# The mix's bias row is added in the first pass, and the last pass gets a new order on GpSimd and ScalarE and two banks more

### What is the reference?

```python
# x: [10000, 512] float32, 2500 edges src -> dst
xn = layernorm(x)
x = x + gnn(xn, src, dst) + mix(xn)       # gnn: 3 layers, each normed to rows of length 1
x = x + ffn(layernorm(x))                 # 8 experts, the best 2 of them weighted

# the end of a gnn layer
rst = relu(rst); h = rst / max(sqrt(sum(rst * rst)), 1e-12)

# mix: features of the fourth degree of q and k, 8 heads of 64
out = (phi_q @ kv) / (phi_q @ ksum + 1e-6)
return out @ Wp + bp                      # bp is the bias row that the change moves
```

### Which lines change?

In the first pass GpSimd adds the row `bp` to x, in place, behind the norm, and the sum is stored to a new DRAM buffer `xb`; x of the next group is loaded once these stores have landed. In the last pass `xin` is loaded from `xb`, and the bias product is gone from TensorE, with the copy and the subtraction that prepared its row. `b_mix` and `b_w2` get two banks each. GpSimd does `floor` and `rnorm` at the head of a step rather than behind `shift`, and ScalarE does `y` ahead of `h`.

```diff
 # build_pass_a, sync
+            (the loads of k.bias and k.bp stand ahead of those of the edges)
             def body(g):
+                sp.wait_ge(xb_done, J * (g + 1))
+                alone(sp, w.sp_waited)
+                for i in range(2):
+                    store_pair(sp, k.xb, x, g, 2 * i, xb_out)
                 sp.wait_ge(xn_done, J * (g + 1))
                 alone(sp, w.sp_waited)
-                if not is_last(g):
-
-                    load_group(sp, x, arg["x"], g + 1, x_in)
-
                 for i in range(2):
                     store_pair(sp, k.hs[0], xn, g, 2 * i, xn_out)
+                if not is_last(g):
+                    sp.wait_ge(xb_out, 64 * (g + 1))
+                    alone(sp, w.sp_waited)
+                    load_group(sp, x, arg["x"], g + 1, x_in)
+
...
 # build_pass_a, gpsimd
+            def add_row(g):
+                for j in range(J):
+                    pool.wait_ge(xn_done, J * g + j + 1)
+                    alone(pool, w.pool_waited)
+                    pool.tensor_tensor(x[:, j, :], x[:, j, :], k.bp[0:PT, :], ALU.add).then_inc(xb_done, 1)
...
                 if not is_last(g):
                     rstds(g + 1)
+                    add_row(g + 1)
...
 # build_pass_d
-        b_ty, b_tq, b_mix, b_ts, b_w1, b_w2 = (w.ps(n) for n in ("b_ty", "b_tq", "b_mix", "b_ts", "b_w1", "b_w2"))
+        b_ty, b_tq, b_ts, b_w1 = (w.ps(n) for n in ("b_ty", "b_tq", "b_ts", "b_w1"))
+        b_mix, b_w2 = ([w.ps(f"{n}{i}") for i in range(2)] for n in ("b_mix", "b_w2"))
...
 # sync (and the same in the first loads)
-                    load_pair(sp, xin, arg["x"], group(n, jn) + 1, jn - 1, x_in[jn // 2])
+                    load_pair(sp, xin, k.xb, group(n, jn) + 1, jn - 1, x_in[jn // 2])
...
 # gpsimd
             def body(s, j):
+                n, jn = s + 2, (j + 2) % J
+                if ok(n):
+                    pool.wait_ge(ss_done, n + 1)
+                    ... floor, rnorm
                 n, r = s - 1, slot2(j - 1)
                 if ok(n):
                     ... var, rstd, product, shift
-                n, jn = s + 2, (j + 2) % J
-                if ok(n):
-                    ... floor, rnorm
...
 # tensor
-                    need(pe, x2_done, s)
-                    pe.matmul(b_mix[0:PT, :], one[:, :], bp[:, :], start=True, stop=False)
+                    need(pe, x2_done, s - 1)
...
-                    need(pe, res_done, n)
+                    need(pe, res_done, n - 1)
...
 # scalar
-            act.activation(bp[:, :], k.bp[:, :], ACT.Copy).then_inc(w_hi, 1)
...
-                n, jn = s + 2, (j + 2) % J
-                if ok(n):
-                    ... h, behind rnorm_done
                 n, jn = s - 1, (j - 1) % J
                 if ok(n):
                     ... y, behind shift_done
+                n, jn = s + 2, (j + 2) % J
+                if ok(n):
+                    ... h, behind rnorm_done
```

More of the change, by code:

```diff
@@ L250, in build_pass_a @@
             "gz_done", "half_done", "phi_done", "ph_hi", "ph_lo", "kacc_done", "acc_done", "p1_done"))
-        xn_out = w.sem("xn_out")
+        xn_out, xb_done, xb_out = w.sem("xn_out"), w.sem("xb_done"), w.sem("xb_out")
         p_out = [w.sem(f"p_out{i}") for i in range(2)]
@@ L306, in _ @@
                                      arg[f"L0_mix_{z}G{m + 1}"]).then_inc(g_in, 16)
+            for l in range(3):
+                sp.dma_start(k.bias[:, l, :], arg["L0_gnn_b"][l:l + 1, :].partition_broadcast(P)).then_inc(rows_in, 16)
+            sp.dma_start(k.bp[:, :], arg["L0_mix_bp"].rearrange("(o n) -> o n", o=1).partition_broadcast(P)).then_inc(rows_in, 16)
             sp.dma_start(k.drow[0:PT, 0:E].bitcast(I32), arg["dst"].rearrange("(o e) -> o e", o=1).partition_broadcast(PT)).then_inc(edges_in, 16)
@@ L314, in _ @@
             wt.load(sp, 2)
-            for l in range(3):
-                sp.dma_start(k.bias[:, l, :], arg["L0_gnn_b"][l:l + 1, :].partition_broadcast(P)).then_inc(rows_in, 16)
-            sp.dma_start(k.bp[:, :], arg["L0_mix_bp"].rearrange("(o n) -> o n", o=1).partition_broadcast(P)).then_inc(rows_in, 16)
             def body(g):
+                sp.wait_ge(xb_done, J * (g + 1))
+                alone(sp, w.sp_waited)
+                for i in range(2):
+                    store_pair(sp, k.xb, x, g, 2 * i, xb_out)
                 sp.wait_ge(xn_done, J * (g + 1))
                 alone(sp, w.sp_waited)
-                if not is_last(g):
-                    load_group(sp, x, arg["x"], g + 1, x_in)
                 for i in range(2):
                     store_pair(sp, k.hs[0], xn, g, 2 * i, xn_out)
+                if not is_last(g):
+                    sp.wait_ge(xb_out, 64 * (g + 1))
+                    alone(sp, w.sp_waited)
+                    load_group(sp, x, arg["x"], g + 1, x_in)
                 for i in range(2):
@@ L339, in _ @@
             sp.wait_ge(xn_out, 64 * G)
+            sp.wait_ge(xb_out, 64 * G)
             for i in range(2):
@@ L384, in _ @@
             rstds(0)
+            pool.wait_ge(rows_in, 64)
+            add_row(0)
             groups(pool, body)
@@ L1055, in build_pass_d @@
         b1_raw, b1 = w.sb("b1_raw", [P, FG]), w.sb("b1", [P, FG], F32R)
-        bp = w.sb("bp", [P, D], F32R)
         one_raw, one = w.sb("one_raw", [P, PT]), w.sb("one", [P, PT], F32R)
@@ L1112, in _ @@
                 load_pair(sp, qin, k.phi_q, 0, 2 * i, q_in[i])
-                load_pair(sp, xin, arg["x"], 0, 2 * i, x_in[i])
+                load_pair(sp, xin, k.xb, 0, 2 * i, x_in[i])
             sp.wait_ge(zeroed, 4)
@@ L1162, in body @@
             def body(s, j):
+                n, jn = s + 2, (j + 2) % J
+                if ok(n):
+                    pool.wait_ge(ss_done, n + 1)
+                    alone(pool, w.pool_waited)
+                    pool.tensor_scalar(floor[:, jn:jn + 1], ss[:, jn:jn + 1], NORM_EPS2, None, ALU.max).then_inc(floor_done, 1)
+                    pool.wait_ge(floor_done, n + 1)
+                    pool.tensor_tensor(rnorm[:, jn:jn + 1], floor[:, jn:jn + 1], k.minus_half[0:PT, 0:1], ALU.pow).then_inc(rnorm_done, 1)
                 n, r = s - 1, slot2(j - 1)
@@ L1214, in body @@
                     mm.then_inc(tq_full, 1)
-                if isinstance(s, int) and s == 0:
-                    pe.wait_ge(w_lo, 1)
                 if ok(s):
                     pe.wait_ge(tq_lo, s + 1)
-                    need(pe, x2_done, s)
-                    pe.matmul(b_mix[0:PT, :], one[:, :], bp[:, :], start=True, stop=False)
+                    need(pe, x2_done, s - 1)
                     for c in range(C):
                         part = slice(c * PT, (c + 1) * PT)
-                        mm = three(pe, b_mix[0:PT, :], qt[0][:, j % 2, part], qt[1][:, j % 2, part], m_hi[:, c, :], m_lo[:, c, :], False, c == C - 1)
+                        mm = three(pe, b_mix[j % 2][0:PT, :], qt[0][:, j % 2, part], qt[1][:, j % 2, part], m_hi[:, c, :], m_lo[:, c, :], c == 0, c == C - 1)
                     mm.then_inc(mix_full, 1)
@@ L1229, in body @@
                     if isinstance(s, int) and s == U:
-                        pe.wait_ge(w_lo, 5)
+                        pe.wait_ge(w_lo, 4)
                     pe.wait_ge(ts_lo, 2 * (n + 1))
-                    need(pe, res_done, n)
+                    need(pe, res_done, n - 1)
                     for c in range(HC):
                         part = slice(c * PT, (c + 1) * PT)
-                        three(pe, b_w2[0:PT, :], st[:, part], st_lo[:, part], w2[:, c, :], w2_lo[:, c, :], c == 0, False)
-                    mm = pe.matmul(b_w2[0:PT, :], st[:, HC * PT:(HC + 1) * PT], w2[:, HC, :], start=False, stop=True)
+                        three(pe, b_w2[j % 2][0:PT, :], st[:, part], st_lo[:, part], w2[:, c, :], w2_lo[:, c, :], c == 0, False)
+                    mm = pe.matmul(b_w2[j % 2][0:PT, :], st[:, HC * PT:(HC + 1) * PT], w2[:, HC, :], start=False, stop=True)
                     mm.then_inc(out_full, 1)
@@ L1255, in body @@
                 if isinstance(s, int) and s == 2:
-                    pe.wait_ge(w_lo, 3)
+                    pe.wait_ge(w_lo, 2)
                 n = s - 2
@@ L1303, in body @@
                     act.activation(qt[0][:, slot2(j + 1), :], b_tq[:, 0:C * PT], ACT.Copy).then_inc(tq_hi, 1)
-                n, jn = s + 2, (j + 2) % J
-                if ok(n):
-                    act.wait_ge(rnorm_done, n + 1)
-                    need(act, xh_done, n - 1)
-                    act.activation(h[:, jn % 2, :], pin[:, jn, :], ACT.Relu, scale=rnorm[:, jn:jn + 1]).then_inc(h_done, 1)
                 n, jn = s - 1, (j - 1) % J
@@ L1316, in body @@
                                    scale=rstd[:, jn % 2:jn % 2 + 1]).then_inc(y_done, 1)
+                n, jn = s + 2, (j + 2) % J
+                if ok(n):
+                    act.wait_ge(rnorm_done, n + 1)
+                    need(act, xh_done, n - 1)
```

(13 more changed lines are left out.)

### Where does the old version spend its time?

The page is one execution under the profiler, slowest core; times in us unless marked ns, Lnnn a source line. Parts: engine busy times, 40 slices in busy tenths (PEclk is TensorE's granted clock), DMA queues, the critical chain, the costliest instruction groups (busy, mean ns, idle before and its releaser), DMA issues. The chain is left out here.

```text
span 2766.0 us, 46813 instructions
## 1 busy us (share of the span) xinstructions
PE 2542.7 (92%) x13418; PEld 2126.4 (77%) x13418; DVE 1648.2 (60%) x3948; ACT 1066.9 (39%) x2080; POOL 1207.3 (44%) x1584
## 2 busy tenths in 40 slices
PE   6999999999999999959799976999776999999997
PEld 5888888888888888847688865888665777777876
DVE  4554545545455454436455654555556888888886
ACT  2233232322323223224344433444335555555552
POOL 3443343433434335327222273222466656666561
PEclk9999999999999999979899988999898999999999
DMA  5223221232212321156677765777555444444431
GB/s 141 60 60 102 69 67 59 63 100 71 63 59 67 96 74 59 45 137 103 204 237 239 223 135 130 242 238 237 154 92 151 118 135 122 123 135 124 126 121 52
DMA packets 147023, 334.19 MB, mean 121 GB/s; under 512 B 61815, under 2 KB 61879, under 8 KB 144191
## 3 DMA queue, kind: packets, MB, share of 16 engines
q1 hardware_dynamic: 107264, 302.24, 36.1%
q0 software_dynamic: 39680, 31.02, 6.4%
HBM read 153.69 MB, written 179.25 MB: 120 GB/s over the span
## 5 line engine op out<-in xcount | busy, mean ns | idle before, releaser
L558 DVE SCALAR_TENSOR_TENSOR a_ztl<-a_ring,a_zb,a_zth 128x500 fp32r<-128x500 f32 x160 | 116.5, 738 | 348.6 <-ACT a_zth L471 348.6
L87 PE MATMUL l_pp<-w_self_h,l_hth 128*125 128x512 f32 x640 | 266.9, 417 | 0.6 <-DVE l_htl L870 0.5
L89 PE MATMUL a_ring<-a_xth,a_w_lo 128*128 128x500 f32 x640 | 254.3, 397 | 0.0
L87 PE MATMUL a_ring<-a_xth,a_w_hi 128*128 128x500 f32 x640 | 249.6, 390 | 4.2 <-issue 4.2
L89 PE MATMUL l_pp<-w_self_h,l_htl 128*125 128x512 f32 x640 | 253.5, 396 | 0.0
L88 PE MATMUL l_pp<-w_self_l,l_hth 128*125 128x512 f32 x640 | 252.8, 395 | 0.0
L88 PE MATMUL a_ring<-a_xtl,a_w_hi 128*128 128x500 f32 x640 | 249.3, 390 | 0.0
L493 ACT ACTIVATE a_gz<-a_ring 125x256 f32<-125x256 f32 x320 | 122.1, 382 | 302.0 <-PE a_ring L89 301.3
L875 DVE TENSOR_TENSOR l_pout<-l_pp,bias 125x512 f32<-125x512 f32 x160 | 110.6, 691 | 213.8 <-PE l_pp L89 213.8
L887 ACT ACTIVATE l_h<-l_pin,l_rnorm 125x512 f32<-125x512 f32 x160 | 115.8, 724 | 264.6 <-POOL l_rnorm L850 264.5
L848 POOL TENSOR_SCALAR l_floor<-l_ss 125x1 f32<-125x1 f32 x160 | 38.0, 238 | 395.6 <-DVE l_junk L862 395.6
(11 more groups left out here) (234 smaller groups left out, 7517.5 us busy)
## 6 DMA issues: line engine op xcount, KB each, us to landing
l_pin<-kept_p SPq DMA_DIRECT2D x80, 448.0 KB
kept_h<-l_h SPq DMA_DIRECT2D x80, 448.0 KB
kept_p<-l_pout SPq DMA_DIRECT2D x80, 448.0 KB
a_x<-in_x SPq DMA_DIRECT2D x20, 896.0 KB
kept_h<-a_xn SPq DMA_DIRECT2D x40, 448.0 KB
kept_p<-a_pout SPq DMA_DIRECT2D x40, 448.0 KB
kept_phi_q<-a_phq SPq DMA_DIRECT2D x40, 448.0 KB
d_pin<-kept_p SPq DMA_DIRECT2D x40, 448.0 KB
```

The lines of the kernel that those rows point to most:

```text
L87: pe.matmul(out, a_hi, b_hi, start=first, stop=False)
L89: return pe.matmul(out, a_lo, b_hi, start=False, stop=last)
L558: dve.scalar_tensor_tensor(zt[1][:, m, :], ring[m][:, 0:GT], zb[:, i, m:m + 1], zt[0][:, m, :].bitcast(F32), ALU.add, ALU.subtract).then_i ...
```

### How fast was the old version?

| what | value |
|---|---|
| time, median of 3 runs | 2769.01 us |
| the profiled execution, and its span | 2768.24 us, 2766.0 us |
| granted TensorE clock over the span | 0.968 of full speed |
| last pass, stretch 2150 to 2700 us | TensorE busy 522.01 us, VectorE 469.61, ScalarE 313.25, GpSimd 336.59; clock 1.00 |
| tile steps in that stretch | 68 to 69 |
| GpSimd addition of 125x512 in it | 1.3 us |
| the bias product into `b_mix` | 69 matmuls, 476 ns each as recorded, overlapping their neighbours |
| first pass, stretch 0 to 1100 us | TensorE busy 1071.64 us, VectorE 560.09, GpSimd 444.00; clock 1.00 |
| DMA while a group's phi_q, x and normed rows move (1 MB each) | 212 to 285 GB/s |
| period of a group in the first pass | 57.5 us (x loads issued at 382.8 and 440.3 us) |

### Faster or slower?

Run time went up by 4.3%.

The changed kernel takes 2886.66 us (median of 4 runs, 2884.46 to 2891.62) against 2769.43 us before: ratio 1.0426, 95% interval 1.0408 to 1.0444, slower. The profiled execution has a span of 2884.9 us at a mean granted clock of 0.943 (before 2766.0 us, 0.968).

What follows compares the result with a forecast made beforehand. The prediction took VectorE to become the bound of the last pass. From 2769 us it took 60 us off for the last pass and added 25 us for the first: 2734 us, range 2703 to 2766.

Steps and rivals of the forecast that it cites:

- the new order and banks rid VectorE of its waits, and it becomes the bound: Last pass: VectorE loses its two waits, 57.7 us in 68 steps, and becomes the bound, saving at most 0.85 us a step.
- 0.75 us a step, 60 us: Last pass: gain counted a step, below the 0.85 us maximum because st becomes ready only just in time; 60 us less.
- The bias product's 0.3 us on TensorE: Last pass: TensorE loses the bias product, about 0.3 us, besides its wait of 0.75 us.
- x about 5.5 us later, with about 4 us that VectorE can spare: First pass: x about 5.5 us later, VectorE can be about 4 us late before TensorE stalls; about 1.3 us a group lost.
- 25 us for the first pass: First pass: loss from the later load of x, about 1.3 us a group, 25 us in 19 groups.
- fit in the 9.26 us that GpSimd idles there: First pass: four GpSimd adds of 1.3 us each fit in GpSimd's idle time of 9.26 us.
- The route to slower that was named: x 5 us later than counted, groups stall 4.5 us, last pass gains only 0.6 us a step: 2807 us; slower 0.08.

### Why was the prediction wrong?

The forecast was 2734 us, faster by 35; the kernel took 2886.66 us. The main cause of the slowdown is the first pass, which got 102.5 us longer. x of the next group is loaded only when the sum of this one is stored, so it arrives too late, and GpSimd's additions of the bias row slow VectorE's norms at the same time, so that TensorE stands and then runs at half clock. With both mended, and one instruction added ahead of VectorE's last loop, the kernel took 2736.97 us where the one before took 2768.36 us.

- **In the last pass the new order and banks rid VectorE of its waits, and it becomes the bound: right.** With the new order and banks alone, VectorE waited 3.7 us for the second product in 500 us, where it had waited 40.5 us in 550 us before, and the kernel took 2731.24 against 2766.32 us. Order and banks were not run apart.
- **0.75 us a step, 60 us: too much.** The order and banks alone shortened the last pass by 34.7 us, 0.43 us a step. VectorE's idle time did fall by 60 us. But the sum left the durations as they were, and VectorE's busy time grew by 25 us: with `shift` done earlier, GpSimd's 1.3 us additions start while VectorE does `qn`, and `qn` went from 0.71 to 1.19 us. Held behind `qn`, they leave it at 0.71, and the kernel got 8.4 us faster, no more; two small operations of the gating steps then take 16.2 us of the 38.9 that `qn` gives back.
- **The bias product's 0.3 us on TensorE: worth little.** The last pass was 591.7 us without it and 596.3 with it, both with the new order and without stalls, though TensorE's busy time differed by 18.5 us. It is VectorE, with next to no waits left, that sets the pace.
- **x about 5.5 us later, with about 4 us that VectorE can spare: right for the late x alone.** The statistics started 4.5 us late. (5.5 less 4 is 1.5 us a group and 28 us in all; the forecast wrote 1.3 and 25.) In the changed kernel with the additions held back until all four norms are done, x was 4.74 us late in the traced group, and TensorE stood 20.5 us in 1050, or 1.2 us a group; a group took 1.7 us more than before.
- **25 us for the first pass, because the four additions "fit in the 9.26 us that GpSimd idles there": the step that failed.** It took 102.5 us. The forecast asked only whether GpSimd has time and put the additions' effect on VectorE at nothing. They ran beside the norms, which took 3.83 us instead of 1.91, and that came on top of the lateness in the same chain: 4.5 and 1.9 us less the 4 that could be spared is 2.4, and in the traced group TensorE stood 2.6. It then ran 3.3 us at clock 0.51, which the sum did not price either. Over 1050 us it stood 54.3 us, about 3.2 a group; a group takes 5.2 us more than before, and the other 2 go with the clock, 0.96 in place of 1.00. Late additions alone took 72 us off the changed kernel (2814.67 us), the earlier load alone 61 us (2826.04), and with either the clock was 1.00 from 100 to 1150 us. The two are far from independent: with one mended the first pass ended at 1216.8 or 1221.9 us, with both at 1190.5, with neither at 1285.1, or 1270.3 in another execution. Only what exceeds the slack costs, and the clock makes it cost more.
- **No forecast at all: instruction loading.** Without the preparation of the bias row, VectorE's program is one instruction shorter ahead of its last loop, and at each of the five returns of that loop it stood for about 8.4 us. One memset of 125x1 put back there removed all five; the last pass fell from 645.0 to 591.7 us and the kernel to 2824.75 us. The changed kernel moves five instruction packets in each round of the loop, and with the memset none. So the loop's place decides; where the edges of the loaded pieces lie was not measured. The Trainium skill, "Advanced Engine Details and Errata", section "ISA Cache", says that the instruction memory of an engine other than TensorE holds two pieces of 256 instructions each. By that page, as an estimate, VectorE's loop, for which the trace records 278 instructions a round, needs a third piece only when it starts in the last 21 places of one. The trace agrees in that the loop ran without any loading in one place and moved packets in each round when it stood one instruction earlier.
- **The route to slower that was named** (x 5 us later still, 86 us lost in the first pass, 48 gained in the last: 2807 us) pointed at the right pass, and its 86 us came near by luck: x was no later than counted, and the loss came from the slowed norms and the clock. It missed the stalls in the last pass, which got 14.0 us longer in place of 48 shorter.

The Trainium skill, "SBUF — State Buffer", section "SBUF: two separate sides", says that GpSimd and VectorE share a port pair that one of them holds for a whole instruction, against VectorE's operations with two inputs in SBUF or in a two-port mode. By that rule the trace agrees: `qn` (two inputs in SBUF) and the norms stretched and recovered when the additions moved, while the bias rows, which read PSUM and SBUF, took 1.27 us for two beside the additions and 1.29 just before them. That the port is the reason is the page's rule; the runs show only which operations stretch.

The first group has a delay of its own: the first two loads of x are 45.8 us apart, 35.8 before. SyncE issues the sum's stores at 40.5 us, the normed rows' at 43.1 and x at 48.7, where it had issued x at 38.7, ahead of its stores. With the late additions, the early load and the memset together the second group's x is still loaded 7.5 us later than before. No run takes this delay away, so what it costs in the end stays open.

### What carries over to other kernels?

Before moving work to an idle engine, ask what it will overlap there. Idle time on GpSimd was not free here while VectorE did operations with two inputs in SBUF, or a norm from SBUF to SBUF, and a large addition held up a 125x32 operation for its whole length. Add up delays along one chain before comparing them with the slack, since the first few microseconds were free and each one behind them cost more than itself through the clock. When a time moves without reason, look at the instruction queue's packets and at idle time with no releaser ahead of a loop's first instruction, and try one instruction more.

### What did the runs show of the hardware?

- VectorE's `chosen`, 125x32, takes 0.18 us alone and 1.33 us where an addition of 125x512 on GpSimd starts with it. GpSimd's additions stretch as well: `xh` takes 1.31 us on average before the change and 1.47 after it.
- Moving a VectorE loop by a single instruction cost five stalls of about 8.4 us and 53.3 us in all, with five packets of the instruction queue in each round of the loop where there had been none.
- 2.6 us of standing on TensorE, in a first pass where it is otherwise full, were followed by 3.3 us at the lower clock level; with the late additions alone its clock was 1.00 from 100 to 1150 us.
- 1 MB more in a burst of 3 MB moved at 253 to 328 GB/s. With 20 MB more stored over the first pass, its groups came 57.4 us apart as before once the load and the additions were moved, so the bytes themselves cost no time there.
